# Return loads at once, later stores ahead of the second group, and the first scatters spread over more turns

### Which function is being tuned?

```python
x = x + gnn(layernorm(x), edges) + mix(layernorm(x))
tokens = layernorm(x)
probs = softmax(tokens @ router_w.T)
rw, re = top_k(probs, 2); rw = rw / rw.sum()
out = tokens
for e in range(8):
    h = gelu(tokens @ w1[e] + b1[e])
    out = out + combine[:, e] * (h @ w2[e] + b2[e])   # combine: rw at re, else 0
return x + out
```

### Which lines change?

The first group's 24 scatters go one a turn, two in every third turn, in place of two in every turn: turns 106 to 123 in place of 106 to 117. The return loads of the second group are issued all at once into 13 places of their own (12 of them in the area of the unit results, so that they wait for the results of both groups to be stored), with two results of a token side by side in memory; four semaphores, each for three or four tiles, tell of their landing. The second group's output is stored from ScalarE's queue. SyncE issues the stores of units 26 to 28 behind the load of unit 30, then that of unit 29 behind the load of unit 31, and that of unit 30 behind the load of unit 32; before, each came four loads behind.

```diff
@@ -213,6 +213,8 @@
         take = carve(HsA_area.rearrange("p t a d -> p (t a d)").bitcast(fp32))
         ys = take(128, YS, D)
         to = take(128, YS, dt=i32)
+
+        yb = HsA_area.rearrange("p t a d -> p (t a d)").bitcast(fp32)[0:P, 0:YS * D].rearrange("p (t k d) -> p t k d", k=2, d=D)
 
         spare = carve(tTt.rearrange("p a k n -> p (a k n)"))(128, UNITS[1])
 
@@ -354,7 +356,7 @@
         u_ld, u_st = sems("u_ld", XS), sems("u_st", -(-UNITS[0] // YB) + -(-UNITS[1] // YB))
         u_T, u_xT, u_w, u_m1, u_g, u_m2, u_y = (sem("u_T"), sem("u_xT"), sem("u_w"), sem("u_m1"), sem("u_g"), sem("u_m2"),
                                                 sem("u_y"))
-        y_ld, y_back, y_acc, x_out = sems("y_ld", YG), sems("y_back", YG), sem("y_acc"), sem("x_out")
+        y_ld, y_back, y_acc, x_out = sems("y_ld", YG), sems("y_back", 4), sem("y_acc"), sem("x_out")
         q_go, q_mlp, q_moe = sem("q_go"), sem("q_mlp"), sem("q_moe")
         q_w, q_z, q_tab, q_iota, q_idx, q_oh, q_mm, q_add = (sem("q_w"), sem("q_z"), sem("q_tab"), sem("q_iota"), sem("q_idx"),
                                                              sem("q_oh"), sem("q_mm"), sem("q_add"))
@@ -448,6 +450,14 @@
             g = unit_group[q]
             nth = (q - unit_base[g]) // YB
             return u_st[nth + (-(-UNITS[0] // YB) if g else 0)], 16 * min(YB, UNITS[g] - nth * YB)
+
+        def both_results(t):
+            at = t - GROUPS[1][0]
+            return yb[:, at, :, :] if at < YS // 2 else yg[:, at - YS // 2, :, :]
+
+
+        BACK = [GROUPS[1][0] + GROUPS[1][1] * k // 4 for k in range(5)]
+        back_of = {t: k for k in range(4) for t in range(BACK[k], BACK[k + 1])}
 
         def group_end(t):
             g = group_of[t]
@@ -613,37 +623,37 @@
                 sp.wait_ge(u_y, q + 1)
                 sp.dma_start(ys_dram[q * 128:(q + 1) * 128, :], ys[:, q % YS, :]).then_inc(st_block(q)[0], 16)
 
-            y_rows = y_dram[0:2 * P * GROUPS[1][1], :].rearrange("(k n) d -> n k d", k=2)
+            y_rows = y_dram[0:2 * P * GROUPS[1][1], :].rearrange("(n k) d -> n (k d)", k=2)
 
             def load_results(t):
-
                 at = (t - GROUPS[1][0]) * P
-                if t == GROUPS[1][0]:
-                    for q in range(unit_base[1], NUNIT, YB):
-                        sp.wait_ge(*st_block(q))
-                sp.wait_ge(y_acc, t - YG + 1)
                 for r in (slice(0, WIDE), slice(WIDE, P)):
-                    sp.dma_start(yg[r, t % YG, :, :], y_rows[at + r.start:at + r.stop, :, :]).then_inc(y_back[t % YG], 16)
-
-            def store_out(t):
+                    sp.dma_start(both_results(t)[r, :, :].rearrange("p k d -> p (k d)"),
+                                 y_rows[at + r.start:at + r.stop, :]).then_inc(y_back[back_of[t]], 16)
+
+
+            def stores_behind(q):
+                if q == unit_base[1] - 1:
+                    return range(q - 4, unit_base[1] - 2)
+                if q >= unit_base[1] - 1:
+                    return [q - 2] if q - 2 < UNITS[0] else []
+                return [q - 4] if q >= 4 else []
+
+            for q in range(NUNIT):
+                load_unit(q)
+                for a in stores_behind(q):
+                    store_unit(a)
+            for t in range(GROUPS[0][1]):
                 sp.wait_ge(y_acc, t + 1)
                 sp.dma_start(out[tile_cols(t), :], x_all[:, t, :]).then_inc(x_out, 16)
-
-            for q in range(NUNIT):
-                load_unit(q)
-                if 0 <= q - 4 < UNITS[0]:
-                    store_unit(q - 4)
-            for t in range(GROUPS[0][1]):
-                store_out(t)
+            for g in range(2):
+                for q in range(unit_base[g], unit_base[g] + UNITS[g], YB):
+                    sp.wait_ge(*st_block(q))
             for t in range(GROUPS[1][0], NT):
                 load_results(t)
-                if t - GROUPS[1][0] >= YG - 1:
-                    store_out(t - YG + 1)
-            for t in range(NT - YG + 1, NT):
-                store_out(t)
             sp.wait_ge(g_bad, 1)
             slow = sp.value_load(bad[0:1, 0:1], min_val=0, max_val=1)
-            sp.wait_ge(x_out, 16 * NT)
+            sp.wait_ge(x_out, 16 * (GROUPS[0][1] + 2 * GROUPS[1][1]))
 
 
             with sp.If(slow):
@@ -1621,11 +1631,12 @@
                 if t < GROUPS[1][0]:
                     dve.wait_ge(y_ld[t % YG], 32 * (t // YG + 1))
                 else:
-                    dve.wait_ge(y_back[t % YG], 32 * ((t - GROUPS[1][0]) // YG + 1))
+                    dve.wait_ge(y_back[back_of[t]], 32 * (BACK[back_of[t] + 1] - BACK[back_of[t]]))
                 dve.wait_ge(t_acc, t + 1)
                 acc = x_all[:, t, :]
-                step(v.scalar_tensor_tensor(acc, yg[:, t % YG, 0, :], wts[:, 0, t:t + 1], acc, ALU.mult, ALU.add))
-                v.scalar_tensor_tensor(acc, yg[:, t % YG, 1, :], wts[:, 1, t:t + 1], acc, ALU.mult, ALU.add).then_inc(y_acc, 1)
+                y2 = yg[:, t % YG, :, :] if t < GROUPS[1][0] else both_results(t)
+                step(v.scalar_tensor_tensor(acc, y2[:, 0, :], wts[:, 0, t:t + 1], acc, ALU.mult, ALU.add))
+                v.scalar_tensor_tensor(acc, y2[:, 1, :], wts[:, 1, t:t + 1], acc, ALU.mult, ALU.add).then_inc(y_acc, 1)
 
             def combine_beside(q):
 
@@ -1982,6 +1993,12 @@
                     if 0 <= q - 14 < NT:
                         tok_acc(q - 14)
 
+
+            for t in range(GROUPS[1][0], NT):
+                act.wait_ge(y_acc, t + 1)
+                for r in (slice(0, WIDE), slice(WIDE, P)):
+                    act.dma_start(out[t * P + r.start:t * P + r.stop, :], x_all[r, t, :]).then_inc(x_out, 16)
+
             act.wait_ge(g_bad, 1)
             slow = act.value_load(bad[0:1, 0:1], min_val=0, max_val=1)
             with act.If(slow):
@@ -2124,7 +2141,7 @@
                 pool.wait_ge(g_bad, 1)
 
                 first, n = GROUPS[1]
-                g.iota(hrow[:, first:first + n, D:D + 1], pattern=[[P, n], [0, 1]], base=0, channel_multiplier=1,
+                g.iota(hrow[:, first:first + n, D:D + 1], pattern=[[2 * P, n], [0, 1]], base=0, channel_multiplier=2,
                        allow_small_or_imprecise_dtypes=True)
                 g.memset(euler[:, :], math.e)
                 g.iota(iota_q[:, :], pattern=[[1, QM]], base=0, channel_multiplier=0, allow_small_or_imprecise_dtypes=True)
@@ -2151,7 +2168,7 @@
 
             def second_rows(first, n):
                 ids = tok[:, first:first + n, D:D + 1]
-                mark(g.tensor_scalar(ids, ids, float(P * GROUPS[1][1]), None, ALU.add))
+                mark(g.tensor_scalar(ids, ids, 1.0, None, ALU.add))
 
 
             def gather(t):
@@ -2196,7 +2213,7 @@
                     hb(1, t)
                 if 0 <= turn - AT[2] - 4 < NT:
                     hb(2, turn - AT[2] - 4)
-                some_scatters(2, turn)
+                some_scatters(2 if turn % 3 == 0 else 1, turn)
                 if turn == AT[2]:
                     token_constants()
                 if turn == first_end + 6:
```

### What does the profiler show before the change?

One profiled execution on the slowest core, in us unless ns is written; L12 is line 12 of the kernel. 1 busy time (PEld: TensorE's weight loads), 2 busy tenths in 40 slices (PEclk: granted clock), 3 DMA queues, 4 the chain that ended last, 5 costly groups with the idle time before them and its releaser, 6 DMA issues.

```text
span 1141.0 us, 20689 instructions
## 1 busy us (share of the span) xinstructions
PE 1005.1 (88%) x7153; PEld 764.0 (67%) x7153; DVE 681.3 (60%) x1664; ACT 375.3 (33%) x1102; POOL 455.4 (40%) x635
## 2 busy tenths in 40 slices
PE   7999999789999999997898999999988988898840
PEld 5688987567888888854465467556655667787730
DVE  7565356778999999422476234237754575456634
ACT  3332322344555555512132022102211132564410
POOL 7275554200243443324243123123337524728770
PEclk9899999899999999999999899999998998999985
DMA  8300120004330000000500000310003203654455
GB/s 208 133 12 1 12 58 17 23 2 172 104 47 1 2 2 1 2 1 1 143 1 1 1 1 1 122 60 1 1 3 97 72 10 90 177 146 139 131 163 176
DMA packets 77070, 66.62 MB, mean 58 GB/s; under 512 B 28665, under 2 KB 73093, under 8 KB 76882
## 3 DMA queue, kind: packets, MB, share of 16 engines
q1 hardware_dynamic: 65906, 51.34, 15.8%
q0 software_dynamic: 11056, 13.90, 4.6%
HBM read 40.72 MB, written 32.81 MB: 64 GB/s over the span
## 4 chain that ended last, share of the span: by engine, by line
PE 57%; DVE 14%; POOL 10%; issue 7%; ACT 5%; DMA 4%; SPq 2%; DVEq 0%; POOLq 0%; ACTq 0%
PE bank L919 18%; PE bank L811 5%; PE bank L824 5%; PE bank L1026 4%; PE bank L952 4%; PE bank L1037 4%; PE bank L895 4%; PE bank L938 3%; POOL xs_rows L2149 2%; DMA arena<-xs_rows 2%; DVE arena L1402 2%; PE bank L788 2%; POOL work L2108 2%; DMA arena<-y_rows 2%; POOL small L2025 1%
## 5 line engine op out<-in xcount | busy, mean ns | idle before, releaser
L895 PE MATMUL bank<-arena,HsA 125*128 125x250 fp8e4 (+1 forms) x1200 | 160.5, 274 | 0.0
L919 PE MATMUL bank<-arena,tokens 125*128 125x500 fp8e4 (+2 forms) x700 | 143.8, 357 | 0.0
L919 PE MATMUL bank<-arena,HsA 125*128 125x500 fp8e4 (+2 forms) x700 | 143.0, 356 | 0.0
L2024 POOL TENSOR_SCALAR small<-small 125x1 f32<-125x1 f32 x75 | 26.8, 358 | 260.3 <-DVE small L1445 189.8
L1878 ACT ACTIVATE arena<-bank 125x500 fp8e4<-125x500 f32 (+1 forms) x175 | 95.2, 551 | 82.7 <-PE bank L876 81.4
L895 PEld LDWEIGHTS bank<-arena,HsA 125*128 125x128 f16 x1200 | 109.8, 97 | 15.2
L919 PEld LDWEIGHTS bank<-arena,tokens 125*128 125x128 f16 x700 | 68.2, 98 | 62.2 <-issue 4.2
L1402 DVE TENSOR_TENSOR arena<-arena 128x1024 f16<-128x1024 f16 x150 | 107.8, 735 | 2.0 <-PE bank L876 1.6
L919 PEld LDWEIGHTS bank<-arena,HsA 125*128 125x128 f16 x700 | 68.5, 100 | 59.5 <-issue 2.3
L1439 DVE TENSOR_TENSOR work<-bank,rows_area 125x256 f32<-125x256 f32 x75 | 31.7, 423 | 113.2 <-PE bank L952 112.3
L2099 POOL TENSOR_TENSOR small<-small 125x1 f32<-125x1 f32 x50 | 29.0, 580 | 151.2 <-DVE small L1448 151.0
(11 more groups left out here) (266 smaller groups left out, 1847.6 us busy)
## 6 DMA issues: line engine op xcount, KB each, us to landing
xs_rows<-in_x SPq DMA_DIRECT2D x2, 3125.0 KB
arena<-xs_rows SPq DMA_DIRECT2D x33, 128.5 KB, 2.7
arena<-in_L_ffn_w SPq DMA_DIRECT2D x16, 256.0 KB, 3.9
arena<-xs_rows SPq DMA_DIRECT2D x31, 128.0 KB, 3.6
ys_rows<-HsA SPq DMA_DIRECT2D x31, 128.0 KB
h_rows<-rows_area SPq DMA_DIRECT2D x5, 625.0 KB
acc_rows<-tokens SPq DMA_DIRECT2D x5, 625.0 KB
tokens<-acc_rows SPq DMA_DIRECT2D x5, 625.0 KB
```

The costliest lines, as they stand in the source:

```text
L895: ins = mm(bank[4 + f][:, 0:w * P], lhsT=HsA[:, i, part, f * 128:(f + 1) * 128], rhs=table(at, w, i), start=(i == 0 and part == 0), stop=( ...
L919: ins = mm(bank[b][:, 0:w * P], lhsT=hs_of(l)[:, i, part, f * 128:(f + 1) * 128], rhs=table(at, w, i), start=(i == 0 and part == 0), stop= ...
```

### How fast was the old version?

| what | value |
|---|---|
| median of three runs | 1145.73 us (1145.24 to 1151.39) |
| the profiled execution, its own time | 1142.72 us |
| its span | 1141.0 us |
| TensorE busy | 1005.1 us (88%) |
| GpSimd busy | 455.4 us (40%) |
| `xs_rows` scatter, issue to landing, median | 4.1 us |
| load of a unit of the first group, issue to landing, median | 3.6 us |
| chain that ended last, TensorE's share | 57% |

### What was expected?

It took TensorE, fed by the chain of tokens, to bound the first scatters' stretch, then GpSimd's row transfers, and last the return loads. Its terms, -10 + 8 + 10 - 6 = +2 us, gave 1147 us, range 1137 to 1156.

### Did it help?

Run time stayed within half a per cent, up by 0.4%.

The changed kernel takes 1151.35 us (median of 20 runs, 1147.07 to 1156.32) and the kernel before 1145.99 us (median of 20). The ratio is 1.004, with a 95% interval of 1.0026 to 1.0053: slower by 0.4%, or about 4.6 us (the two medians are 5.4 us apart). The two profiled executions took 1147.07 and 1142.72 us, with spans of 1145.3 and 1141.0 us, so they show the difference at about its size.

The account below looks back on a forecast made before the run.

Parts of the forecast that it names:

- within 0.5%: Whole kernel: the case of a time within 0.5% of the kernel before, chance 0.42.
- Spreading the first group's scatters: First group's burst: with scatters a turn apart, GpSimd's stops and TensorE's idle times of 3.80 and 2.82 us go; -10 us.
- both of GpSimd's stops in the burst would go: First group's scatters: GpSimd's 4.71 us stop and the second such stop should vanish when scatters are a turn apart.
- the slow matmuls: TensorE after each idle time in the burst: about 2 us of slow matmuls, an estimate, counted in the 10 us gain.
- A late unit 0: First unit: arrives near 934.6 us but TensorE transposes it at 927.05, with the last tokens' work behind; +8 us.
- Later loads: Units 31 to 33: loads issued behind stores of units 28 to 30 become exposed, about 4 us each; +10 us.
- Return loads at once: End of the kernel: thirteen adds need about 13 us of VectorE and 26 issues need 10; -6 us.
- The opposing way: Units 31 to 33: their loads hide behind units in flight, leaving 1137 us; the strongest way to a faster end.

### Why the prediction came out near, and which terms were off

I forecast 1147 us, a sum of four terms of +2 us, with "within 0.5%" as the likeliest case. The kernel measured 1151.35 us against 1145.99, ratio 1.004 (1.0026 to 1.0053). The main cause of the slower time is SyncE's new order: the loads of units 31, 32 and 33 stand behind stores of results that TensorE has only just made or has yet to make. With the old store order alone put back in the changed kernel it took 1135.87 us, ratio 0.991 to the kernel before; its profiled span was 13.7 us shorter than the changed kernel's, and TensorE's three waits of 3.26, 3.29 and 3.29 us for a load shrank to one of 0.38 us. The other parts together are a gain that this order eats up. The mechanisms of the four terms were in the main the right ones. That their sum came so near is in part luck: a late unit 0 was priced 1.9 us too high and the late loads 3.5 us too low, and these errors cancel in part.

- *Spreading the first group's scatters, forecast -10 us:* measured -9.8 us from the norm of turn 106 to the token transpose of turn 124 (73.4 to 63.6 us). The size was right; the step that both of GpSimd's stops in the burst would go was not. GpSimd still stopped, for 2.19 and 1.43 us. What the spread gave is room: with mostly one scatter in a turn the norms behind a stop come only a little late. TensorE, which had waited 3.80 and 2.82 us behind the stops, waited 0.35 us behind the first, 0.48 us between the two and not at all behind the second. That is 5.8 of the 9.8 us; the other 4 are the slow matmuls, which the forecast had put at about 2 us behind each wait: TensorE's granted clock was 0.81 of full from 874 to 900 us before and 1.00 after the change. With two scatters in every second turn there was less room, and the same stretch took 69.4 us.
- *A late unit 0, forecast +8 us:* measured +6.1 us. TensorE waited 5.77 us for the load. The last scatter took 4.00 us to land, as assumed, but the load took 2.08 us, not the 3.6 us that I took from the median of the first group's loads. Most of those ran beside scatters and stores; this one ran while less else did (the DMA engines were busy 34% of 915 to 925 us, and 63% of 955 to 1005). The Trainium skill's page DMA: Bandwidth & Descriptors (Latency and other measured facts) says "Lighter HBM load → smaller fixed cost"; the trace goes the same way, with loads of 2.0 to 2.2 us for unit 0 and the three late units and 3.6 to 4.3 us in the chain at 964 to 1000 us, but it does not tell that cost from time spent behind other transfers.
- *Later loads, forecast +10 us:* measured +13.5 us, the term that was most mis-sized. I put about 4 us on each late load. A unit took 6.75 us for 1.98, so 4.8 us each; two of the three lie ahead of the store of unit 30, and the stretch up to that store grew by 9.6 us (69.0 to 78.6). Of the 4.8 us 3.3 are the wait for the load, and most of the rest is TensorE's clock, which this term of the forecast left out: the granted clock was 0.83 of full from 1005 to 1033 us, and after each wait a group of second-layer matmuls (four of 128x256) took 1.72 us, where it takes 0.87 at the full 2.4 GHz; that is the 1.2 GHz level. TensorE: Matmul & The Clock Gate in the Trainium skill (What's actually happening) names these two levels, the lower after idle time; this trace shows it after each of the three waits. The remaining 3.9 us came later, while GpSimd gathered: beyond its usual gaps of 0.30 us it waited 5.2 us for VectorE in place of 1.3, as the three late loads had put the units off by 9.0 us and the gathers by only 6.1. With the old store order that wait was gone. I had named it without giving it a size of its own.
- *Return loads at once, forecast -6 us:* measured -5.7 us from the last result scatter to the end (32.1 to 26.4 us). With the scatters and the store order both put back, so that only the loads at once, their layout and the output stores from ScalarE's queue were left, the kernel took 1140.98 us, ratio 0.9937 (0.9909 to 0.9965). The forecast named 13 us of adds and 10 us of issues and did not add them up to its 6 us; of the 19.8 us from the first load to the start of the last add (24.7 before), 5.2 go by before the first add, some 12 are adds and 2.7 are waits for loads.
- *The opposing way*, that the loads of units 31 to 33 hide behind units in flight, did not happen with this order.

The sum of the measured stretches is -9.8 + 6.1 + 9.6 + 3.9 - 5.7 = +4.1 us, beside 4.3 us between the spans. The net gain of the spread, 3.4 to 3.7 us by the traces, is not resolved by the times alone, whose intervals overlap with and without it. Why single runs of the changed kernel range from 1147 to 1156 us stays open.

### What carries over to other kernels?

In a queue that works in order, a store that waits for a fresh result delays every load behind it: look at how many units of work lie between the load and its first use, and keep that lead when stores are moved. When a burst on one engine is spread out to free that engine, look at who waits for the last piece of it; here 9.8 us were won and 6.1 given back. A load's price in a quiet stretch is not its median over the whole trace.

### What was not expected of the hardware?

The stop of GpSimd between indirect scatters does not go away when the scatters are spread. In the kernel before the tenth scatter of the first group started 6.06 us after the ninth (868.10 to 874.16), in the changed kernel 4.67 us (874.86 to 879.53), although the scatters ahead of it were spread over 22 us and not 15; the nineteenth started 4.40 and 4.75 us after the eighteenth. In the changed kernel a norm and a short wait for VectorE lie in between, but GpSimd's idle time just before these two scatters, 2.19 and 1.43 us, is put down to nothing that the profile shows; before every other scatter of the group it is 0.2 to 0.4 us. In the second group the tenth came 4.65 and 4.17 us after the ninth. But it is not a plain count of nine: there the nineteenth came 1.79 and 1.49 us after the eighteenth, and the next stop lay ahead of the twenty-third (5.31 and 5.41 us). And the 57 indirect transfers of the gathering stretch, 24 gathers and 33 scatters of results, show no such stop: the profile's issue waits there are 0.3 us at most. What sets the stop off was not tried and stays open.
